# Edge rows stage: the gathers of own rows moved four steps behind the edge table's, their stores six

**Profiler page.** The page is one execution under the profiler, slowest core; times in us unless marked ns, Lnnn a source line. Parts: engine busy times, 40 slices in busy tenths (PEclk is TensorE's granted clock), DMA queues, the critical chain, the costliest instruction groups (busy, mean ns, idle before and its releaser), DMA issues. The chain is left out here.

```text
span 2271.0 us, 35267 instructions
## 1 busy us (share of the span) xinstructions
PE 1441.7 (63%) x8142; PEld 1093.2 (48%) x8275; DVE 1610.4 (71%) x5772; ACT 1278.8 (56%) x4370; POOL 1363.2 (60%) x1376
## 2 busy tenths in 40 slices
PE   0299999978856656627775216777799637666400
PEld 0188888867842222227664115777565424333200
DVE  7577878877948999979998554555478648888500
ACT  0088988874534545439998226776522237777500
POOL 2577777755777777500000777777546677776277
PEclk9999999999977888769998558998799867778655
DMA  7278888766621111116775327777533268888311
GB/s 254 99 203 233 234 236 237 231 184 181 198 85 47 44 44 43 30 38 219 248 243 181 97 85 240 256 255 237 183 90 101 61 205 241 254 262 245 101 45 44
DMA packets 331157, 369.61 MB, mean 163 GB/s; under 512 B 39286, under 2 KB 224739, under 8 KB 330608
## 3 DMA queue, kind: packets, MB, share of 16 engines
q1 hardware_dynamic: 290224, 286.90, 40.4%
q0 software_dynamic: 40768, 80.87, 13.1%
HBM read 210.02 MB, written 160.50 MB: 163 GB/s over the span
## 5 line engine op out<-in xcount | busy, mean ns | idle before, releaser
L1893 POOL DMA_INDIRECT x<-e_y,by_end_store_at x98 | 96.5, 985 | 330.7 <-DVE e_y L686 303.0
L1064 ACT ACTIVATE d_y<-d_u,d_shift,d_norm_inv 128x128 f32<-128x128 f32 x586 | 243.9, 479 | 0.2 <-issue 0.2
L662 DVE BATCH_NORM_STATS2 d_norm_stats<-d_u 128x6 f32<-128x128 f32 (+1 forms) x782 | 170.5, 281 | 6.8
L2031 POOL DMA_INDIRECT h<-e_y,by_start_store_at x98 | 101.8, 1039 | 79.1 <-issue 43.3
L1084 DVE SCALAR_TENSOR_TENSOR d_u<-d_summed,d_x 128x512 f32<-128x512 f32 x196 | 131.6, 671 | 22.3 <-PE d_summed L1030 12.8
L2323 POOL DMA_INDIRECT last<-e_y,e_store x98 | 96.3, 983 | 76.4 <-DMA last<-h_y 46.8
L1050 ACT ACTIVATE d_x_t<-d_turned 128x512 f32<-128x512 f32 x196 | 113.9, 581 | 48.0 <-PE d_turned L1018 47.8
L1372 POOL DMA_INDIRECT x<-e_y,by_end_store_at x98 | 97.0, 990 | 64.8 <-DVE e_y L686 34.4
L2309 POOL DMA_INDIRECT e_xa<-h,by_end_own_at x98 | 107.8, 1100 | 46.4 <-issue 25.5
L1556 POOL DMA_INDIRECT at_xb<-x,by_end_other_at x98 | 115.6, 1180 | 29.9 <-issue 29.9
L1556 POOL DMA_INDIRECT at_xa<-x,by_end_own_at x98 | 112.7, 1150 | 32.5 <-issue 29.2
(11 more groups left out here) (446 smaller groups left out, 5154.2 us busy)
## 6 DMA issues: line engine op xcount, KB each, us to landing
d_x<-x SPq DMA_DIRECT2D x291, 256.0 KB, 4.8
x<-d_y SPq DMA_DIRECT2D x194, 256.0 KB, 2.2
h<-d_y SPq DMA_DIRECT2D x97, 256.0 KB, 3.8
h_h<-h SPq DMA_DIRECT2D x97, 256.0 KB, 5.1
last<-h_y SPq DMA_DIRECT2D x97, 256.0 KB, 4.3
edge_table<-so_table SPq DMA_DIRECT2D x2, 3234.0 KB
so_table<-edge_attr SPq DMA_DIRECT2D x2, 3136.0 KB
own_ends<-p_own SPq DMA_DIRECT2D x24, 256.0 KB, 3.1
```

The lines of the kernel that those rows point to most:

```text
L662: last = dve.bn_stats(nm["stats"][0:p, s, j, :], rows[:, j, :])
L1064: last = act.activation(y[0:p, s, j, 0:128], u[0:p, s, j, :], ACT.Identity, scale=norm["inv"][0:p, s, j:j + 1], bias=shift[0:p, s, j:j + 1])
```

**Starting point.**

| what | value |
|---|---|
| time, median of 3 (lowest to highest) | 2273.95 us (2273.08 to 2275.49) |
| the profiled execution's own time | 2272.75 us |
| its span | 2271.0 us |
| GpSimd busy in the span | 1363.2 us (60%) |
| TensorE / VectorE / ScalarE busy in the span | 63% / 71% / 56% |
| 350 to 400 us: PE, DVE, ACT, POOL busy | 47.39, 39.71, 44.03, 38.58 of 50 us |
| 350 to 400 us: granted TensorE clock, DMA share | 1.00, 0.79 |

**Task.**

```python
def _L0_gnn_ref(node_features, edge_features, src, dst, W, b):
    agg_src = jax.ops.segment_sum(node_features[src], dst, num_segments=50000)
    agg_edge = jax.ops.segment_sum(edge_features, dst, num_segments=50000)
    h = jnp.concatenate([node_features, agg_src, agg_edge], axis=1)
    return jax.nn.relu(h @ W.T + b)
...
# of the fourth layer: the factors of an edge, which do not depend on the nodes
    bf = jnp.exp(-gamma * (dist[:, None] - muk) ** 2)
    bf = _ssp(bf @ W1 + b1)
    bf = _ssp(bf @ W2 + b2)
    cut = _smooth_cutoff(dist)[:, None]
    msg = h[src] * edge_feat * bf * cut
...
x = _layernorm(x + _L0_gnn_ref(x, edge_attr_128, src, dst, L0_gnn_W, L0_gnn_b), axis=-1)
```

**Change tried.** In the list of GpSimd's parts the gathers of own rows get lag 4 instead of 0: those of group g are issued in step g + 4, behind the table's gathers of group g + 4 and the other rows' of group g + 2. In the list of SyncE's parts their stores get lag 6 instead of 2. Buffers, waits and the number of instructions stay as they are.

```diff
@@ def sync(sp), in edge_rows_stage
-        return [(2, store_own, 1), (5, store_total, 2), (6, store_factor, 3)], finish
+        return [(6, store_own, 1), (5, store_total, 2), (6, store_factor, 3)], finish
@@ def gpsimd(pool), in edge_rows_stage
-        return [(0, gather_table, 0), (2, gather_other, 1), (0, gather_own, 2)], None
+        return [(0, gather_table, 0), (2, gather_other, 1), (4, gather_own, 2)], None
```

**Outcome.** The kernel needs nearly the same time, 0.43% less.

| what | before | after |
|---|---|---|
| time, median (lowest to highest), 6 runs each | 2273.62 us (2271.28 to 2275.66) | 2264.62 us (2261.74 to 2266.37) |
| ratio of after to before, 95% interval | | 0.9957 (0.9946 to 0.9968) |
| profiled execution, its span | 2272.75 us, 2271.0 us | 2262.63 us, 2260.9 us |
| the next stage's first instruction starts | 510.69 us | 501.48 us |
| last gather of other rows starts | 491.75 us | 480.58 us |

The change makes the kernel faster by 0.43% (0.32% to 0.54%). Of the 10.1 us between the two spans 9.2 us are there when the changed stage ends.

The account below looks back on a forecast made before the run. The prediction took the stage as bound by GpSimd's gathers (294 at 1.3 us, 382 us). The stage could end 10.5 us sooner, of which it took 9.5 us off: 2264.5 us, range 2260.5 to 2270.5.

Parts of the forecast that it names:

- GpSimd's last 13 us: At the stage's end: the last 10 gathers (13 us) become own rows, which nobody computes on.
- GpSimd has no slack: Over the stage: 294 gathers at 1.3 us are 382 us; none is removed, so GpSimd still ends near 493 us.
- The start: At the stage's start: the compute chain starts no sooner, as TensorE's own work fills the first three steps.
- The pace of the compute chain: Over some 22 steps: it must win 0.48 us a step; TensorE's wait of 0.87 us a step leaves room.
- The end of the stage: After the last gather: landing 2.3 us, store 3.1, issue half a microsecond, barrier 1.5; end near 500.2 us, 10.5 us sooner.
- The rival of the prediction: Engines behind GpSimd: own pace near 15.6 us a step wins nothing, or lower clock costs 6 us: 2280 us; slower 0.05.

**Why the prediction was right.**

**The main cause, by measurement.** GpSimd's gathers, issued without a pause, set the pace of the stage. In the kernel before, TensorE waited for the rows of the edges' other ends ("other rows") in nearly every step of the stage, one group of up to 512 edges a step, and began these groups' transposes every 15.76 us on average (156.32 us for group 1, 471.49 us for group 21). The change moves the gathers of the rows of the edges' own ends ("own rows"), which are only stored, behind them. GpSimd isn't faster by that, but its other rows come earlier: from the end of a group's gathers to its transposes it was 2.2 to 3.5 us before (groups 0 to 22), and it is 21.7 us in group 2 after. With this head start TensorE no longer waits and takes a group every 15.18 us (155.53 and 459.14 us), and in group 21 there are 9.6 us of it left. So its last group began at 486.93 instead of 499.06 us, and the next stage at 501.48 instead of 510.69 us. That stands for 9.2 of the 10.1 us between the spans of the two traces; the measured ratio is 0.9957 (0.9946 to 0.9968).

**Two effects, and neither is worth anything by itself.** With own gathers late in the first 20 steps and then caught up, so that the last gathers were again those of other rows, TensorE was 11.4 us ahead of the kernel before at group 20 and then stood 11.7 us for the last rows: ratio 0.9999 (0.9990 to 1.0008). With only the last 10 own gathers moved behind the others, TensorE was as late as before at the end, and GpSimd stood 9.89 us for row numbers that a late VectorE had yet to make: ratio 1.0001 (0.9992 to 1.0010). Together they give 9 us. With half the lag (own rows two steps later instead of four) the head start was used up at group 16, TensorE waited again, and 4.8 us were won: ratio 0.9979 (0.9969 to 0.9989). The prediction had named both conditions, that GpSimd's last 13 us must be work that nobody waits for, and that the compute chain must get there as much earlier.

**GpSimd has no slack: right, its end a little off.** I had said that 294 gathers at 1.3 us fill the stage and that GpSimd ends near 493 us whatever their order. It ended at 495.70 us. The first gather started 0.3 us later; the rest is longer gathers. In the kernel before, 22 of them took over 1.04 us, and what they took above 1.00 us sums to 3.66 us; after, it was 39 of them and 6.13 us. What lengthens them stays open. That the other engines are busier doesn't explain it all: with only the last 10 own gathers late, TensorE was as slow as before, and yet there were 20 such gathers with 4.94 us in sum above 1.00 us, one of them of 1.79 us.

The Trainium skill, "Perfetto Trace Analysis", section "Identifying the Most-Contended Engine", holds the share of busy time to be what shows which engine to work on first, for VectorE, ScalarE and GpSimd. From 150 to 450 us of the trace before, GpSimd has the lowest of all, 230.21 of 300 us or 77%, and yet it set the pace: 229 gathers with 0.30 us of issue before each are 230.2 + 68.7 = 298.9 us. Here the measurement goes against the page, because the issue time between two gathers isn't in the busy time.

**The start: right.** I had said that the compute chain can't begin sooner. TensorE began the first group's transposes at 141.42 us before and 141.74 us after, though the first of that group's gathers went from 133.02 to 122.94 us.

**The pace of the compute chain: right, with the room smaller than the wait.** I had taken TensorE's wait for other rows, 0.87 us a step, as the most that a step could become shorter, had worked out that 0.48 us a step was needed, and had warned that a part would turn into other waits. The step became shorter by 0.58 us. Of the 13.0 us of waits in the stretch from 250 to 480 us, 5.7 us came back before the biases' product and behind ScalarE. The steps of the changed kernel, 15.17 us nearly throughout, are also those of the kernel with half the lag up to group 15 and of the one with the own rows caught up, until it waits again. So the chain behind GpSimd has this pace of its own. From 150 to 450 us TensorE was busy for 297.88 of 300 us at a granted clock of 1.00, so it is most likely TensorE's own work that sets it; no run made that work smaller to show it.

**The end of the stage: right, by two small misses that cancel in part.** I had expected the next stage at 500.2 us, from the end of GpSimd's gathers, the landing and the store of the last own rows; that would be 10.5 us, and I took off 9.5. Measured: 501.48 us. GpSimd ended 2.9 us later than I took, and from there to the next stage it took 5.8 us instead of 7.4 (1.91 us to the store for 2.3, and 3.87 us from the store on for 5.1). No row stood behind the 1.0 us between 10.5 and 9.5, so that the median came out 0.1 us from the forecast 2264.5 us is luck; that it lies in the range is not. With the last 10 own gathers left out (and so wrong rows for these edges) the next stage began at 499.28 us, 2.2 us earlier, while TensorE's last group stayed where it was: the own rows are now the last to finish.

The time from the end of the last own gather (495.70 us) to the store that waits for it (497.61 us) is 1.91 us. The Trainium skill, "DMA: Bandwidth & Descriptors", section "Anatomy of one DMA — SWDGE (gpsimd) path", gives a DMA from GpSimd a fixed cost of about 2.0 us, most of it the confirmation of the last write. The trace agrees in size if GpSimd's own 1.01 us for the gather is counted apart (2.92 us with it); no run here shows what the 1.91 us consist of. Whatever is gathered last has this time and all its consumers behind it, and so the order of the last gathers counts.

**The stores' later place gives nothing by itself, as far as tested.** With only the stores of own rows one step later, SyncE's waits for own rows (20.4 us from 150 to 450 us before) were gone and the time stayed: ratio 1.0002 (0.9993 to 1.0012). A larger shift of the stores alone was not run.

**The rival of the prediction fell.** It held that the engines behind GpSimd have a pace of their own close to 15.6 us a step, so that nothing is won, and that a lower granted clock costs some 6 us in the later stages. Their pace is 15.18 us a step. The granted clock behind the stage is 0.80 in both traces, and over the whole span 0.843 before and 0.842 after (0.837 to 0.842 in the six runs after). The 9.2 us at the stage's end became 10.1 us at the kernel's, so these two traces show no loss there.

**What to carry to other kernels.**

Where one engine issues a queue of transfers without a pause, write down for each which consumer stands behind it: those that nobody computes on belong at the end of the queue, as filler while the pipeline behind the last needed transfer drains. It takes a shift all along, not just at the end: the consumers must have gained the time step by step, and the gain stops at the smaller of the new tail and what the consumers' own pace allows. The shift is a head start of fixed size, 16 gathers or 20.8 us here, and not a faster queue. The faster consumers use it up, here 12.1 us from group 2 to group 21, or 0.64 us a step. So its size has to fit the number of steps: half the shift (ratio 0.9979) was used up at group 16 of 25 and gave about half the gain.

**What the runs showed of the hardware.**

An indirect gather of 128 rows of 512 bytes mostly kept GpSimd 1.00 us, with 0.30 us before the next, in every order tried. From its end to the start of the instruction that waits for the rows it was 1.91 us (a store) and 1.94 us (a transpose). What I had not expected are single gathers of 1.3 to 1.8 us (1.80 us at 480.58 us after the change; 1.79 us with half the lag, and as much with only the last 10 own gathers late). Before the change 22 of 294 took over 1.04 us, after it 39; these few tenths moved the end of GpSimd's chain by 2.5 us. Their cause is open.
